# Depthwise convolution on TensorE: v loaded straight into the buffer that the matmuls read as weights

## The edit

The staging ring, its semaphore and the GpSimd copies are gone. The DMAs of `load_v` write `v_t` itself, laid out as half, line, channel; each line is 64 channels (256 bytes) in a partition. The matmul takes one channel of all lines as weights: neighbouring weights were 16 bytes apart, and are 256 bytes apart. The ones row is written once by four DMAs. PE waits for all chunks of a half by their DMA semaphore. The loads of the first two halves go out one chunk a step from step 150 of `project_in` (before: one every second step from step 144); a later half is loaded to the buffer of the half two before it, when that one's convolutions are done.

```diff
-            v_t = shared[:, 0:VT_SIZE].rearrange("p (a o l c) -> p a o l c", a=2, o=NQH, l=LINE)
-            v_s = shared[:, VT_SIZE:VT_SIZE + VS_SIZE].rearrange("p (b l c) -> p b l c", b=VB, l=VL)
+            v_t = shared[:, 0:VT_SIZE].rearrange("p (a l c) -> p a l c", a=2, l=LINE)
...
 def load_v(sp, g, hh, ch):
-    if hh * VCH + ch >= VB:
-        sp.wait_ge(s_vc, hh * VCH + ch - VB + 1)
...
-                sp.dma_start(v_s[VR * r + r0:VR * r + r1, ch % VB, :, :], src[r0:r1]).then_inc(done, 16)
+                sp.dma_start(v_t[VR * r + r0:VR * r + r1, a, l0:l0 + VL, :], src[r0:r1]).then_inc(done, 16)
...
-def lay_out_v(nc, g, k, ch):
-    return nc.gpsimd.tensor_copy(g["v_t"][0:VR + VK, k % 2, :, ch * VL:(ch + 1) * VL, :],
-                                 g["v_s"][0:VR + VK, ch % VB, :, :].rearrange("p j (g c) -> p g j c", c=CB))
...
                     if t == MIX_STEP:
...
+                        for r in range(2):
+                            for a in range(2):
+                                row = VR * r + VW
+                                sp.dma_start(v_t[row:row + 1, a, :, :],
+                                             ones_f[:, 0:C // 2].unsqueeze(1).to_broadcast([1, LINE, C // 2])).then_inc(s_one, 16)
-                    if t >= MIX_STEP and (t - MIX_STEP) % 2 == 0 and t < MIX_STEP + 4 * VCH:
-                        load_v(sp, g, *divmod((t - MIX_STEP) // 2, VCH))
+                    if MIX_STEP <= t < MIX_STEP + 2 * VCH:
+                        load_v(sp, g, *divmod(t - MIX_STEP, VCH))
...
-MIX_STEP, V_WAIT = 144, 6
+MIX_STEP = 150
...
                         if v < NH * HCH:
+                            if s == 0:
+                                sp.wait_ge(s_conv, (hh + 1) * NQH)
                             load_v(sp, g, *divmod(v, HCH))
...
                     for s in range(HCH):
-                        chunks = v_chunks(s) if ahead >= 2 else range(0)
-                        for ch in chunks:
-                            if ch == 0:
-                                pool.wait_ge(s_conv, at(NQH, NQH))
-                            pool.wait_ge(s_vs[ch % VB], v_loaded(i, k + 2, ch))
...
-                        for ch in chunks:
-                            v_out(k, ch)
                         power(at, s)
...
                     if o == 0:
-                        pe.wait_ge(s_vc, at(VCH, VCH))
+                        pe.wait_ge(s_vs[k % 2], at.i * v_half(3) + v_half(k))
...
-                            mm = nc.tensor.matmul(out[:, :, c, :], v_t[VR * r:VR * r + VK, k % 2, o, :, c],
+                            mm = nc.tensor.matmul(out[:, :, c, :], v_t[VR * r:VR * r + VK, k % 2, :, o * CB + c],
                                                   t_w[VR * r:VR * r + VK, o * CB + c, :].rearrange("p (m d) -> p m d", d=2),
                                                   start=(c == 0), stop=True, skip_group_check=True)
```

More of the change, by code:

```diff
@@ L94, in build @@
             t_w = inner.enter_context(nc.sbuf_tensor("t_w", [128, C // 2, 2 * HL], F32))
-            shared = inner.enter_context(nc.sbuf_tensor("shared", [128, VT_SIZE + VS_SIZE + US_SIZE], F32))
-            v_t = shared[:, 0:VT_SIZE].rearrange("p (a o l c) -> p a o l c", a=2, o=NQH, l=LINE)
-            v_s = shared[:, VT_SIZE:VT_SIZE + VS_SIZE].rearrange("p (b l c) -> p b l c", b=VB, l=VL)
-            u_s = shared[:, VT_SIZE + VS_SIZE:VT_SIZE + VS_SIZE + US_SIZE].rearrange("p (b l c) -> p b l c", b=US, l=CH)
+            shared = inner.enter_context(nc.sbuf_tensor("shared", [128, N + 2 * HL * C // 2], F32))
+            v_t = shared[:, 0:VT_SIZE].rearrange("p (a l c) -> p a l c", a=2, l=LINE)
+            u_s = shared[:, VT_SIZE:VT_SIZE + US_SIZE].rearrange("p (b l c) -> p b l c", b=US, l=CH)
             x_last = shared[:, 0:N]
             t_raw = shared[:, N:N + 2 * HL * C // 2].rearrange("p (m n) -> p m n", n=C // 2)
-            s_vs = [inner.enter_context(nc.semaphore(f"v_chunk_loaded_{k}")) for k in range(VB)]
+            s_vs = [inner.enter_context(nc.semaphore(f"v_half_loaded_{k}")) for k in range(2)]
             s_us = [inner.enter_context(nc.semaphore(f"u_chunk_loaded_{k}")) for k in range(US)]
-            s_vc = inner.enter_context(nc.semaphore("v_chunk_laid_out"))
             s_one = inner.enter_context(nc.semaphore("v_ones_set"))
@@ L135, with v_half @@
 LN_CHAIN = 9
[L138 to L150, removed]
+def v_half(k):
+    rows, columns = 4 * 16 * VCH, 6 * 16 * VCH + 2 * 16
+    return (rows if k % 4 < 2 else rows + columns) + k // 4 * (rows + columns)
 def load_v(sp, g, hh, ch):
-    v_d, v_s, s_vs, s_vc = g["v_d"], g["v_s"], g["s_vs"], g["s_vc"]
+    v_d, v_t = g["v_d"], g["v_t"]
     i, k = divmod(hh, 4)
-    if hh * VCH + ch >= VB:
-        sp.wait_ge(s_vc, hh * VCH + ch - VB + 1)
-    done = s_vs[ch % VB]
+    done = g["s_vs"][k % 2]
     a = k % 2
@@ L172, in part @@
             src = v_d[i, at:at + count * W, cs].rearrange("(h w) c -> h w c", w=W)
-            sp.dma_start(v_s[VR * r + p0:VR * r + p0 + count, ch % VB, lines[0]:lines[1], :],
+            sp.dma_start(v_t[VR * r + p0:VR * r + p0 + count, a, l0 + lines[0]:l0 + lines[1], :],
                          src[:, l0 + shift + lines[0]:l0 + shift + lines[1], :]).then_inc(done, 16)
@@ L179, in load_v @@
                 part(0, HALO, H - HALO, -1, (1, VL))
-                sp.dma_start(v_s[VR * r:VR * r + HALO, ch % VB, 0, :], v_d[i, 0:HALO, cs]).then_inc(done, 16)
+                sp.dma_start(v_t[VR * r:VR * r + HALO, a, l0, :], v_d[i, 0:HALO, cs]).then_inc(done, 16)
             else:
@@ L187, in load_v @@
                 part(VW - HALO, HALO, 0, 1, (0, VL - 1))
-                sp.dma_start(v_s[VR * r + VW - HALO:VR * r + VW, ch % VB, VL - 1, :],
+                sp.dma_start(v_t[VR * r + VW - HALO:VR * r + VW, a, l0 + VL - 1, :],
                              v_d[i, HALO + N:HALO + N + HALO, cs]).then_inc(done, 16)
@@ L211, in project_in @@
     scales, t_w = g["scales"], g["t_w"]
-    t_raw, x_last, v_t, v_s, s_vs, s_vc, s_one = g["t_raw"], g["x_last"], g["v_t"], g["v_s"], g["s_vs"], g["s_vc"], g["s_one"]
+    t_raw, x_last, v_t, s_vs, s_one = g["t_raw"], g["x_last"], g["v_t"], g["s_vs"], g["s_one"]
     wout_hi, wout_lo, proj_b, proj_c, centre_w = g["wout_hi"], g["wout_lo"], g["proj_b"], g["proj_c"], g["centre_w"]
@@ L380, in _ @@
                         sp.wait_ge(s_pad, 32 * B)
-                        sp.wait_ge(s_one, 1)
+                        sp.wait_ge(s_tw, 8)
                         for k in range(OR):
                             sp.wait_ge(s_out[k], 32 * NTB // OR)
-                    if t >= MIX_STEP and (t - MIX_STEP) % 2 == 0 and t < MIX_STEP + 4 * VCH:
-                        load_v(sp, g, *divmod((t - MIX_STEP) // 2, VCH))
+                        for r in range(2):
[5 more added lines that the diff above has]
+                        load_v(sp, g, *divmod(t - MIX_STEP, VCH))
+                sp.wait_ge(s_one, 64)
+                for k in range(2):
+                    sp.wait_ge(s_vs[k], v_half(k))
                 for n in range(US):
@@ L425, in _ @@
                         nc.gpsimd.tensor_copy(t_w[:, ns, :], t_raw[:, :, ns].rearrange("p m n -> p n m")).then_inc(s_tw, 1)
[L426 to L432, removed]
-                pool.wait_ge(s_tw, 8)
[L434 to L438, removed]
+                pool.wait_ge(s_tw, 8)
             @block.tensor
@@ L865, in mixer @@
     ident, mhalf, t_w = g["ident"], g["mhalf"], g["t_w"]
-    v_t, u_s, s_vs, s_us, s_vc = g["v_t"], g["u_s"], g["s_vs"], g["s_us"], g["s_vc"]
+    v_t, u_s, s_vs, s_us = g["v_t"], g["u_s"], g["s_vs"], g["s_us"]
     bank, pair = g["psum"], g["pairs"]
@@ L909, in then @@
                 return At(self.i, self.k + more)
-        def v_chunks(s):
-            return range(0) if s < 2 else range(s - 2, s - 1) if s < HCH - 2 else range(2 * s - HCH, 2 * s - HCH + 2)
         def groups_of(s):
@@ L932, in _ @@
                     load_next_u(0, n)
-                load_v(sp, g, 2, 0)
                 for n in range(HCH):
@@ L937, in _ @@
                     for s in range(HCH):
-                        v, u, z = hh * HCH + s + 2 * HCH + 1, hh * HCH + s + 2 * HCH - 2, hh * HCH + s - 5
+                        v, u, z = hh * HCH + s + 2 * HCH, hh * HCH + s + 2 * HCH - 2, hh * HCH + s - 5
                         if v < NH * HCH:
+                            if s == 0:
+                                sp.wait_ge(s_conv, (hh + 1) * NQH)
                             load_v(sp, g, *divmod(v, HCH))
@@ L951, in _ @@
             def _(pool):
-                def v_out(k, ch):
-                    lay_out_v(nc, g, k, ch).then_inc(s_vc, 1)
                 def power(at, n):
@@ L1170 @@
 VL = 8
-VB = 4
 VCH = LINE // VL
@@ L1174 @@
 FIRST, TURN, ZOUT, LOUT = 4, 3, 4, 2
-VT_SIZE, VS_SIZE, US_SIZE = 2 * NQH * LINE * CB, VB * VL * C // 2, US * CH * C
+VT_SIZE, US_SIZE = 2 * LINE * C // 2, US * CH * C
 def experts(nc, g):
```

## The computation

```python
B, DIM, H, W = (8, 128, 96, 96)
def _mixer(x, W_in, b_in, dw_w, dw_b, gamma, beta, W_out, b_out):
    uv = x @ W_in.T + b_in
    u, v = jnp.split(uv, 2, axis=-1)
    u = jax.nn.silu(u)
    # depthwise convolution of 7 taps along the sequence, one filter for each of 128 channels
    v = conv1d(v, dw_w, groups=d) + dw_b
    y = u * silu(v)
    y = layernorm(y) * gamma + beta
    return y @ W_out.T + b_out
# sequences: the image read by rows, by columns, and both reversed; the four results are averaged
x = x + mean_of_four(_mixer(...)(_ln_c(x)))
t = t + _L0_ffn_ref(_ln_t(t), ...)      # 8 experts, 2 of them used
```

## The kernel as it stood

| | before |
|---|---|
| time, median of 3 runs | 3966.72 us (3960.28 to 3968.34) |
| profiled execution: its time, its span | 3965.84 us, 3964.0 us |
| convolution matmuls, from first to last start | 589.6 to 2149.3 us |
| 1000 to 1240 us: busy PE, PEld | 172.71, 148.27 us |
| 1000 to 1240 us: busy DVE, ACT, POOL | 219.72, 185.20, 228.32 us |
| 1000 to 1240 us: granted PE clock, DMA share | 0.50, 0.55 |
| 480 to 560 us (end of `project_in`): DMA share, GB/s | 0.87, 228 |

### Its profile

How to read it: one execution, slowest core, us unless ns; L and a number is a source line. 1 busy time by engine, 2 the same in 40 slices (tenths; PEclk the granted TensorE clock), 3 DMA queues, 4 the chain that set the end, 5 groups by cost and what they waited for, 6 DMA issues and landing times. The chain is left out here.

```text
span 3964.0 us, 76958 instructions
## 1 busy us (share of the span) xinstructions
PE 3057.7 (77%) x21582; PEld 2017.1 (51%) x21582; DVE 3133.3 (79%) x6959; ACT 2605.7 (66%) x6555; POOL 2946.3 (74%) x3110
## 2 busy tenths in 40 slices
PE   6999966777777777777776488788877878888888
PEld 3666655666666666666665243344333333444333
DVE  4777757999999999999999277777777777777778
ACT  2556646777777777777777366666666666666666
POOL 1333455999999999999999677677777766776776
PEclk8999985555555555555555688989899989989889
DMA  3678684555555555555552421323122221323211
GB/s 151 195 224 234 190 235 122 154 151 152 150 154 149 154 151 151 150 152 150 152 153 82 159 102 65 118 69 116 65 83 98 70 105 65 120 71 111 70 37 38
DMA packets 710303, 507.13 MB, mean 128 GB/s; under 512 B 374869, under 2 KB 671925, under 8 KB 704694
## 3 DMA queue, kind: packets, MB, share of 16 engines
q1 hardware_dynamic: 709814, 501.50, 42.1%
HBM read 312.17 MB, written 188.77 MB: 126 GB/s over the span
## 5 line engine op out<-in xcount | busy, mean ns | idle before, releaser
L1516 ACT ACTIVATE part<-pair,gate 128x128 f32<-128x128 f32 x2304 | 656.9, 371 | 465.1 <-PE pair L1411 258.7
L958 POOL TENSOR_TENSOR rstd<-var,mhalf 96x8 f32<-96x8 f32 x384 | 806.8, 2101 | 64.0 <-DVE var L1131 46.6
L1005 PE MATMUL pair<-t_w,shared 55*96 55x96 f32 x8192 | 812.8, 386 | 52.7 <-ACT sv L1055 31.6
L1005 PEld LDWEIGHTS pair<-t_w,shared 55*96 55x96 f32 x8192 | 745.4, 268 | 128.2 <-ACT sv L1055 98.0
L1590 POOL TENSOR_TENSOR part<-part 128x256 f32<-128x256 f32 x576 | 418.8, 727 | 434.4 <-ACT part L1516 434.0
L1063 ACT ACTIVATE y_t<-y_t,rstd 96x128 f32<-96x128 f32 x1536 | 507.1, 404 | 354.4 <-POOL rstd L958 354.2
L1014 PE MATMUL bank<-ident,y_t 96*128 96x96 f32 x1536 | 350.9, 382 | 418.0 <-POOL y_t L967 417.3
L1731 DVE SCALAR_TENSOR_TENSOR fin<-pair,gate,fin 128x128 f32<-128x128 f32 x1728 | 606.3, 351 | 62.1
L1119 DVE TENSOR_TENSOR y_t<-sv,y_t 96x768 f32<-96x768 f32 x512 | 497.7, 999 | 116.4 <-ACT sv L1055 115.1
L1411 PE MATMUL pair<-ew_hi,tok_hi 128*128 128x512 f16 x1152 | 473.9, 411 | 144.3 <-DVE fin L1731 102.3
L1126 DVE BATCH_NORM_STATS2 stats<-y_t 96x6 f32<-96x256 f32 x1536 | 534.1, 404 | 0.0
(11 more groups left out here) (250 smaller groups left out, 6199.8 us busy)
## 6 DMA issues: line engine op xcount, KB each, us to landing
shared<-v_tokens SPq DMA_DIRECT2D x768, 96.0 KB
shared<-u_tokens SPq DMA_DIRECT2D x384, 192.0 KB, 2.6
v_tokens<-o_v SPq DMA_DIRECT2D x192, 192.0 KB, 2.5
u_tokens<-o_u SPq DMA_DIRECT2D x192, 192.0 KB, 2.9
z_cols<-zt SPq DMA_DIRECT2D x192, 192.0 KB, 2.8
z_rows<-zt SPq DMA_DIRECT2D x192, 192.0 KB, 2.7
zc<-z_cols SPq DMA_DIRECT2D x8, 4608.0 KB, 14.0
zr<-z_rows SPq DMA_DIRECT2D x64, 576.0 KB, 3.8
```

What stands on the lines that cost most here:

```text
L958: nc.gpsimd.tensor_tensor(rstd[0:LINE, n % 3, :, :], var[0:LINE, n % 3, :, :], mhalf[0:LINE, 0:1].unsqueeze(2).to_broadcast([LINE, CH, 2]) ...
L1005: mm = nc.tensor.matmul(out[:, :, c, :], v_t[VR * r:VR * r + VK, k % 2, o, :, c], t_w[VR * r:VR * r + VK, o * CB + c, :].rearrange("p (m d ...
L1516: last = nc.scalar.activation(part[:, t % PR, e, :], pair[1][:, t % 2, e * C:(e + 1) * C], ACT.Copy, scale=gate[:, p, t, 4 + e:5 + e])
```

## On the chip

New time over old: 0.973, so faster.

| | before | after |
|---|---|---|
| time, median | 3967.53 us (3960.28 to 3971.74) | 3859.18 us (3853.61 to 3865.21) |
| ratio after / before | | 0.973, 95% interval 0.9719 to 0.9742 |
| profiled span | 3964.0 us | 3853.3 us |
| first power of the mixer | 628.06 us | 636.15 us |
| last power of the mixer | 2188.53 us | 2079.21 us |

The kernel is 108 us faster (3967.53 - 3859.18), 2.7%. The powers on GpSimd, 12 a half, cut the profiled difference of 110.7 us into three: the mixer from its first to its last power takes 1443.1 instead of 1560.5 us (117.4 less), it starts 8.1 us later, and the last stage is 1.4 us shorter.

A forecast was written before the change was run, and what follows sets the result against it. GpSimd's copies were taken to bound mixer steps 10, 11, 2 and 3, PE steps 4 to 9. Savings of 4.2 us a half over 32 halves, some 134 us, less 10, gave 3842 us, range 3805 to 3905.

The forecast's parts named there:

- Main cause: Mixer: GpSimd is the busiest engine, and removing its copies of v makes the kernel faster; chance of faster 0.81.
- Where in a half it pays: Mixer: GpSimd's copies cost in steps 10, 11, 2 and 3; one removed in steps 4 to 9 saves almost nothing.
- The size: Mixer: 4.2 us saved a half, which over 32 halves gives some 134 us.
- 2.2 us for steps 10 and 11: Mixer steps with two copies each: from 5.23 us to PE's pace of 4.1, saving 1.1 us each.
- 2.0 us for steps 2 and 3: Mixer steps with one copy each, half of 1.97 us: up to 1.0 us saved each.
- 134 were summed and 124 forecast: Mixer: some 134 us over 32 halves, less 10 us for halves not in steady state and other waits.
- PE sets the pace of steps 4 to 11: Mixer: without copies these steps fall to PE's 0.91 us of transposes plus 3.15 us of convolution, 4.06 us.
- the projection stays as it is: Projection: v's 24 chunks come in half the time, but stores already keep DMA engines busy; a few us either way.
- The other side: Mixer convolution: weights 256 bytes apart load a quarter slower, adding 186 us less 124, about 4029 us; chance of slower 0.16.

## Looking back

### Why the prediction was right, and which of its steps were not

The forecast was 3842 us, within 3805 to 3905; measured were 3859.18 us against 3967.53 us before.

**Main cause, as forecast.** The kernel became faster, by 108 us, because GpSimd no longer copies v. Only the copies matter, not the layout that let them go: with the copies kept and the weights moved to 256 bytes apart the kernel took 3965.5 us (0.999 of before, 0.9977 to 1.0002), and with the copies gone and the weights still read 16 bytes apart (mixed-up channels, the same matmuls) it took 3863.0 us (0.9734, 0.9708 to 0.976).

**Where in a half it pays, as forecast.** The argument was that GpSimd bounds steps 10 and 11, which carry two copies each, and steps 2 and 3, which carry one, and that a copy in steps 4 to 9 costs next to nothing. With six dummy copies a half put back in steps 2, 3, 10 and 11 the kernel took 3963.4 us, 104 us more (98 us by the ratios to the kernel before); with six put back in steps 4 to 9 it took 3880.3 us, 21 us more. GpSimd raises the variances to a power once a step; interval n is the time from its power of step n to the next one, and holds the copies of step n + 1. Intervals 9 and 10, with the double copies, went from 5.28 and 5.19 us to 3.99 and 3.93 us.

**The size: 3.84 us a half instead of 4.2.** The estimate summed 2.2 us for steps 10 and 11 and 2.0 us for steps 2 and 3, and put the rest at nothing. Intervals 9 and 10 gave 2.55 us. Intervals 1 and 2 gave 0.99 and 0.55 us: in the second GpSimd's own power took 2.09 us without copies and 1.64 us with them. Interval 3 gave 0.40 us, and intervals 5 to 8 became shorter by 0.07 to 0.23 us, 0.64 us in all. Against that, intervals 4 and 11 became longer, 4.06 to 4.65 and 3.80 to 4.53 us. The copies had hidden part of that: with six of them put back in steps 2, 3, 10 and 11 these two were 4.34 and 3.80 us. My reading is that VectorE's products, done while GpSimd held the others up, now come due there; no run tests it. Over the mixer, from its first to its last power, the saving was 117.4 us, where 134 were summed and 124 forecast; its start came 8.1 us later, which took part of that back.

**Wrong: PE sets the pace of steps 4 to 11.** I added 0.91 us of transposes and 3.15 us of convolution to 4.06 us and took it for a floor. With matmuls of 3.15 us and no copies, a half took 45.22 us, against 45.24 us with matmuls of 2.95 us, and steps were as short as 3.87 us on the mean (interval 5), since batches of matmuls overlap at their ends as the profile models them. So PE was no bound. The forecast of about 4.1 us for these steps came close by luck: intervals 4 to 11 are 4.14 us on the mean, and go from 3.88 to 4.65 us. In the shortest of them VectorE sets the pace: its operations follow one another without a gap, 3.88 us a step after and 4.12 us before. The difference of 0.24 us is GpSimd's copy meeting VectorE's operation on the variances, which took 0.44 us with a copy beside it, ending within 0.03 us of the copy, and 0.17 us without; with copies put back there, 0.44 us and 4.12 us came back too. So a copy in steps 4 to 9 does cost, 0.12 us each on the mean, and the traces show it in VectorE's way. That GpSimd's own time plays no part is not shown: its power, sum and copy in such a step before were 2.29 + 1.04 + 0.61 = 3.94 us, more than the 3.88 us that VectorE needs after, and no run separates the two. The Trainium skill, in SBUF — State Buffer, section "Who interferes with whom", says that VectorE and GpSimd share a port pair which an instruction holds to its end, and that a `tensor_scalar` can need it. The operation on the variances is one, and the traces agree with that rule: it ends when the copy ends.

**Wrong: the projection stays as it is, a few us either way, since its stores keep the DMA engines busy.** The mixer's first power came 8.1 us later. Loading the first two halves of v in half the time makes SyncE's queue issue six DMAs a step instead of four on average, 2.8 us of issuing without a gap. The DMA engines were less busy in that stretch, 0.85 against 0.92 before, so fuller DMA engines do not explain the longer steps. The queue was as full before the change: its issues filled 37.7 of 40 us before and 37.9 after. With the loads back at the old rate and from the old step, the first convolution started 5.4 us earlier, of the 10.4 us by which the change had delayed it, and the kernel took 3854.4 us. Over seven kernels with one trace each, it started at 589.6 to 594.6 us with the old rate and at 600.0 to 603.7 us with the new one. Whether the time itself differs from 3859.2 us isn't settled, since the two ratios' intervals (0.9703 to 0.9735 and 0.9719 to 0.9742) overlap. How much of the queue's time before was its own, and how much was spent on full DMA engines, is open.

**The other side, which did not come.** The fear was that weights 256 bytes apart load a quarter more slowly and bring about 4029 us. They loaded more quickly, 254 against 268 ns on the mean, with and without the copies. The Trainium skill, in SBUF — State Buffer, section "Door 1: The DMA port swizzle", says that SBUF is read in lines of 16 bytes and that each access in a new line costs extra. By that rule 16 and 256 bytes cost the same, each float in a line of its own. The traces show the wider distance 5% cheaper, and the measurement decides.

### What to carry to other kernels

A helper engine's copies cost where that engine ends last: six a half cost about 100 us there, with 1.3 to 1.5 us for two copies of 1.97 us, and six equal ones elsewhere cost 21 us. When they go, the freed time is not all won, as other operations and other steps grow. So split the loop into its steps and look at each one's last wait before adding up busy time. Do not take a sum of batch durations on PE for a floor: measure from the start of one batch to the start of the next, and compare a kernel in which the batches are slower. And when loads are moved closer together, count what the issuing queue has to do in a step, beside the bytes.

### What the runs showed of the hardware

- Weight loads of 55 partitions by 96 floats, at a granted clock of 0.50 to 0.52: 268 ns with 16 bytes between neighbours, 254 ns with 256 bytes, in each of two kernels. Two groups, 32 matmuls, took 3.15 and 2.95 us. The clock does not explain it: the four transposes beside them took 0.91 us in all. Why the closer ones are slower stays open.
- A VectorE `tensor_scalar` of 96 by 8 floats took 0.17 us alone and 0.44 us with a 0.61 us GpSimd copy beside it; the copy took 0.61 us in such steps and about 1.0 us, two in 1.97 us, in others.
- GpSimd's power of 96 by 8 floats in steps 2 and 3 took 1.64 us where a copy stood ahead of it and 2.09 us without copies. What made it longer was not tested.
- At the end of the projection SyncE's queue took 1.72 to 1.82 us to issue four loads of v with the DMA engines 0.85 busy, and 1.7 to 2.65 us before the change with the engines 0.92 busy. Six issues a step (two stores and four loads) filled 2.8 us.
